# Own states of sources: scattered from the softmax stage and loaded plainly in the last one, instead of gathered there

**Profiler page.** One profiled execution on the slowest core, in us unless ns is written; L12 is line 12 of the kernel. 1 busy time (PEld: TensorE's weight loads), 2 busy tenths in 40 slices (PEclk: granted clock), 3 DMA queues, 4 the chain that ended last, 5 costly groups with the idle time before them and its releaser, 6 DMA issues.

```text
span 7743.2 us, 104616 instructions
## 1 busy us (share of the span) xinstructions
PE 5003.0 (65%) x26540; PEld 3469.4 (45%) x26540; DVE 4576.0 (59%) x8424; ACT 2756.6 (36%) x5600; POOL 4816.4 (62%) x4823
## 2 busy tenths in 40 slices
PE   0088788887787899999888899676666611111111
PEld 0055566665565677777544444344444410110110
DVE  8755577776666788888433333777777722222222
ACT  0044455554444344444222222566666600000000
POOL 0055466644554676666577776566666577777777
PEclk9999999998888899999999999777777755555555
DMA  0023466667887898888555554333333232222221
GB/s 15 18 78 87 122 196 196 197 195 179 215 222 207 218 256 251 252 251 252 149 150 152 152 152 139 96 96 95 93 96 96 80 65 65 66 66 64 66 66 56
DMA packets 871313, 1058.31 MB, mean 137 GB/s; under 512 B 144418, under 2 KB 505776, under 8 KB 871078
## 3 DMA queue, kind: packets, MB, share of 16 engines
q1 hardware_dynamic: 717578, 805.42, 33.9%
q0 software_dynamic: 153600, 251.49, 15.0%
HBM read 613.72 MB, written 454.66 MB: 138 GB/s over the span
## 4 chain that ended last, share of the span: by engine, by line
PE 27%; DVE 24%; issue 14%; POOL 14%; ACT 10%; DMA 6%; DVEq 3%; SPq 1%; ACTq 0%; POOLq 0%
PE bank L942 9%; POOL gat L645 6%; PE bank L844 5%; POOL xT L645 5%; DVE x L1662 4%; POOL out_rows L658 4%; DMA xT<-in_x_fm 3%; PE bank L928 3%; ACT x L1115 3%; DVE t L1723 2%; DVE ln3vr L1650 2%; PE bank L1035 2%; ACT mbuf L1085 2%; PE bank L931 2%; PE bank L898 2%
## 5 line engine op out<-in xcount | busy, mean ns | idle before, releaser
L844 PE MATMUL bank<-ident,gat 128*128 128x128 f32 x2400 | 464.2, 326 | 1422.2 <-DVE zT L1691 1315.9
L1085 ACT ACTIVATE mbuf<-t 128x512 f32<-128x512 f32 x500 | 315.3, 631 | 2123.5 <-DVE t L1903 1351.5
L844 PEld LDWEIGHTS bank<-ident,gat 128*128 128x128 f32 x2400 | 329.4, 170 | 1563.1 <-issue 1226.0
L942 PE MATMUL bank<-W2s,hT 128*128 128x128 f32 x6400 | 874.1, 293 | 0.0
L1672 DVE TENSOR_TENSOR gat<-gat,pays 128x512 f32<-128x512 f32 x400 | 272.8, 682 | 970.1 <-DMA gat<-X,pays 952.5
L942 PEld LDWEIGHTS bank<-W2s,hT 128*128 128x128 f32 x6400 | 795.1, 202 | 94.7 <-issue 94.7
L928 PE MATMUL bank<-x1T,W1x 128*128 128x512 f32 x1600 | 804.4, 616 | 24.4 <-ACT x1T L1077 16.3
L671 POOL DMA_INDIRECT pays<-PAY,s_q x400 | 378.8, 947 | 626.5 <-DMA PAY<-payl 338.1
L658 POOL DMA_INDIRECT out_rows<-x,d_out x400 | 455.5, 1139 | 381.3 <-ACT x L1115 284.5
L844 PE MATMUL bank<-ident,x 128*128 128x128 f32 x3200 | 506.9, 282 | 214.1 <-DVE x L1662 210.4
L645 POOL DMA_INDIRECT gat<-in_x_rows,pays x400 | 388.2, 970 | 379.9 <-PE bank L844 275.1
(11 more groups left out here) (342 smaller groups left out, 11926.5 us busy)
## 6 DMA issues: line engine op xcount, KB each, us to landing
X<-x SPq DMA_DIRECT2D x700, 256.0 KB, 3.7
fB<-row_s_same SPq DMA_DIRECT2D x400, 256.0 KB, 5.1
xT<-in_x_fm SPq DMA_DIRECT2D x200, 256.0 KB, 4.5
out_rows<-x SPq DMA_DIRECT2D x200, 256.0 KB
ffB<-rows_last_notlast SPq DMA_DIRECT2D x100, 512.0 KB
Z1T<-zT SPq DMA_DIRECT2D x100, 256.0 KB, 2.1
Z1E<-zE SPq DMA_DIRECT2D x100, 256.0 KB, 2.2
Z2T<-zT SPq DMA_DIRECT2D x100, 256.0 KB, 6.2
```

The lines of the kernel that those rows point to most:

```text
L844: mm = pe.transpose(dst[:, t, :], tiles[t], ident[:, :])
L942: mm = pe.matmul(bMLP[:, t, :], hT[h][s][:, t * P:(t + 1) * P], W2s[:, h, :], start=False, stop=h == HC - 1, skip_group_check=True)
L1085: act.activation(sq[k % 3][s % 2], [bT1, t2[s], bSK, t2[s]][k][:, :, :], ACT.Square).then_inc(S(f"squared{k}", s), 1)
```

**Old kernel.**

| what | value |
|---|---|
| time, median of 3 runs | 7743.24 us (7737.41 to 7751.43) |
| the profiled execution's own time | 7745.12 us |
| its span in the profile | 7743.2 us |
| busy share PE / DVE / ACT / POOL | 65% / 59% / 36% / 62% |
| granted TensorE clock, mean of the span | 0.83 |

**Computes.**

```python
x = LN(x + concat(x, A x, A A x, A A A x) @ W + b)        # (A x)[n] = sum over edges with src = n of weight * x[dst]
x = LN(x + mlp(x, sum/max/mean of edge attributes by dst, u) + x)
x = LN(x + softmax attention over the edges of each dst + x @ Wskip + bskip)
x = LN(x + (x + 3 * A x) / 4)
```

**Patch.** X3 is split into two tables: X3S with one row per sorted source position and X3D with one row per edge. The attention stage now also scatters its third-layer rows (`x3`) into X3S, at the position of the node among the sources, by a new index table `d_own`; rows of nodes that are no source, or that are not the last edge of their destination, get an index beyond the table and are skipped. `d_out` is now built from the sorted keys and skips, besides rows that are not the last of their destination, the rows of nodes that are sources too. The last stage no longer gathers `own`; SyncE's queue loads it from X3S in order. Two more tiles of keys are turned on TensorE, and the loads and the comparison that built `d_out` before are gone. Shortened:

```diff
-            "gathered2": ("scattered2", EI * 64),
+            "ld_own": ("ld_att", EI * 32), 
...
-        X3 = dram("X3", [2 * E_PAD, P])
+        X3S, X3D = dram("X3S", [E_PAD, P]), dram("X3D", [E_PAD, P])
...
-                  (source_store(2, X3, 0, "ln3_out", x3i), 5))
+                  (source_store(2, X3S, 0, "ln3_out", x3i), 5))
...
-                sp.dma_start(rows_at(X3, E_PAD, i * SL + s), x3[s]).then_inc(S("st_x3_", s), 16)
+                sp.dma_start(rows_at(X3D, 0, i * SL + s), x3[s]).then_inc(S("st_x3_", s), 16)
...
-            steps(sp, EI, (spmm_rows(3), 0))
+            all_slots(sp, "owned", EI * 64)
+
+            def own_load(i, s):
+                reuse(sp, "fin_scaled", s, i)
+                sp.dma_start(own[s][:, :, :], rows_at(X3S, 0, i * SL + s)).then_inc(S("ld_own", s), 16)
+
+            steps(sp, EI, (spmm_rows(3), 0), (own_load, 0))
...
             def att_gather(i, s):
                 at(pool, "turned", s, seq(3, i))
                 gather(X2, P, gat[s], cols(d_v, i * SL + s), S("gathered", s))
 
+            def own_scatter(i, s):
+                ready(pool, "ln3_out", s, x3i("att", i))
+                scatter(X3S, [x3[s][:, t, :] for t in range(T)], cols(d_own, i * SL + s), S("owned", s))
+
             def out_scatter(i, s):
                 ready(pool, "ln4_out", s, x4i("att", i))
                 scatter(out, [x4[s][:, t, :] for t in range(T)], cols(d_out, i * SL + s), S("scattered2", s))
 
-            steps(pool, EI, (att_gather, 0), (out_scatter, 6), unrolled=True)
+            steps(pool, EI, (att_gather, 0), (own_scatter, 6), (out_scatter, 6), unrolled=True)
...
             def fin_gather(i, s):
                 at(pool, "turned", s, seq(4, i))
-                gather(X3, P, gat[s], pay_cols(3, i * SL + s), S("gathered", s))
-                reuse(pool, "fin_scaled", s, i)
-                gather(X3, P, own[s], cols(s_v, i * SL + s), S("gathered2", s))
+                gather(X3D, P, gat[s], pay_cols(3, i * SL + s), S("gathered", s))
...
+            def x3_free(i, s):
+                reuse(act, "st_x3_", s, EI + i, 16)
+                reuse(act, "owned", s, i, 64)
+
+            def x4_free(i, s):
+                reuse(act, "scattered2", s, i, 64)
...
-                  (norm(2, x3, lambda i, s: reuse(act, "st_x3_", s, EI + i, 16)), 3),
-                  (norm(3, x4, lambda i, s: reuse(act, "scattered2", s, i, 64)), 3))
+                  (norm(2, x3, x3_free), 3), (norm(3, x4, x4_free), 3))
...
+            dve.tensor_scalar(ownA[:, :], hasd[:, 0:LF], -1.0, 1.0, ALU.mult, ALU.add)
...
-            dve.tensor_scalar(payl[:, :, 3], qlast[:, :], float(E_PAD), None, ALU.add).then_inc(S("payload"), 1)
+            dve.tensor_copy(payl[:, :, 3], qlast[:, :]).then_inc(S("payload"), 1)
...
-            dve.tensor_tensor(vA[:, :], vA[:, :], plast[:, :], ALU.add).then_inc(S("keys_sorted"), 1)
+            dve.tensor_tensor(vA[:, :], vA[:, :], plast[:, :], ALU.add)
+            dve.tensor_tensor(ownA[:, :], ownA[:, :], notlq[:, :], ALU.max)
+            dve.tensor_tensor(outA[:, :], hasd[:, 0:LF], notlq[:, :], ALU.max)
+            dve.drain()
+            dve.scalar_tensor_tensor(out=outA[:, :], in0=outA[:, :], scalar=float(BIG), in1=dA[:, :],
+                                     op0=ALU.mult, op1=ALU.add)
+            dve.scalar_tensor_tensor(out=ownA[:, :], in0=ownA[:, :], scalar=float(BIG), in1=y0,
+                                     op0=ALU.mult, op1=ALU.add).then_inc(S("keys_sorted"), 1)
             dve.tensor_copy(table(s_out), turned_rows(bIN)).then_inc(S("tables"), 1)
-            turned(rounds + 11)
+            turned(rounds + 13)
+            dve.tensor_scalar(table(d_own), turned_rows(bMLP), 1.0, None, ALU.subtract).then_inc(S("tables"), 1)
+            dve.tensor_copy(table(d_out), turned_rows(bSK)).then_inc(S("tables"), 1)
             dve.tensor_copy(table(d_x1), turned_rows(bH0)).then_inc(S("tables"), 1)
             dve.tensor_copy(table(s_v), turned_rows(bH1)).then_inc(S("tables"), 1)
...
-            dve.tensor_tensor(geq[:, :], gdst[:, :], gdn[:, :], ALU.is_equal)
...
-            dve.scalar_tensor_tensor(out=d_out[:, :], in0=geq[:, :], scalar=float(BIG), in1=gdst[:, :],
-                                     op0=ALU.mult, op1=ALU.add).then_inc(S("tables"), 1)
...
-                ready(dve, "gathered2", s, i, 64)
+                ready(dve, "ld_own", s, i, 16)
```

More of the change, by code:

```diff
@@ L102, in by_slot @@
         def by_slot(name):
-            return name.startswith(("ld_", "st_", "gathered", "scattered"))
+            return name.startswith(("ld_", "st_", "gathered", "scattered", "owned"))
         def S(name, s=""):
@@ L165, in gnn_kernel @@
         bias3 = sb("bias3", [3, 3, P], BF16)
-        s_q, s_src, s_v, s_out, d_x1, d_out = (sb(n, [P, EC], I32) for n in (
-            "s_q", "s_src", "s_v", "s_out", "d_x1", "d_out"))
+        s_q, s_src, s_v, s_out, d_x1, d_out, d_own = (sb(n, [P, EC], I32) for n in (
+            "s_q", "s_src", "s_v", "s_out", "d_x1", "d_out", "d_own"))
         d_v = s_src
@@ L198, in gnn_kernel @@
         ccol = early("ccol", [P, 1])
-        gdst, gdn = early("gdst", [P, EC], I32), early("gdn", [P, EC], I32)
-        geq = early("geq", [P, EC])
         ctmp = early("ctmp", [P, EC])
@@ L220, in gnn_kernel @@
         rowq, rowp = early("rowq", [1, P + 1]), early("rowp", [1, P + 1])
-        x1i, vA = early("x1i", [P, LF]), early("vA", [P, LF])
+        x1i, vA, ownA, outA = early("x1i", [P, LF]), early("vA", [P, LF]), mdiff, lp
         ends = early("ends", [1, 2])
@@ L298, in prepared @@
             eng.wait_ge(S("zeroed"), 32)
-            eng.wait_ge(S("tables"), 6)
+            eng.wait_ge(S("tables"), 7)
         PAY0, PAY1 = 5, 2
@@ L398, in _ @@
             sp.dma_start(dstn[:, :], dst_flat[2:E_PAD + 2].rearrange("(p c) -> p c", p=P)).then_inc(S("ld_prep"), 16)
-            for t, a in ((gdst, dst_g), (gdn, dnext_g)):
-                sp.dma_start(t[:, :], a).then_inc(S("ld_prep"), 16)
             for t, a in ((W0I[:, :, :], W0.rearrange("(k p) n -> p k n", p=P)),
@@ L738, in _ @@
             all_slots(pool, "st_x4", 16 * NI)
+            all_slots(pool, "st_x3_", EI * 16)
             pool.wait_ge(S("d_v"), 1)
@@ L824, in _ @@
             keys_turned(bH1, vA, RP)
-            pe.wait_ge(S("tables"), 6)
+            keys_turned(bMLP, ownA, RP)
+            keys_turned(bSK, outA, RP)
+            pe.wait_ge(S("tables"), 7)
             pe.wait_ge(S("W_ready"), 6 + HC)
@@ L1558, in _ @@
             dve.tensor_copy(payl[:, :, 2], y0).then_inc(S("payload"), 1)
-            dve.tensor_scalar(payl[:, :, 3], qlast[:, :], float(E_PAD), None, ALU.add).then_inc(S("payload"), 1)
+            dve.tensor_copy(payl[:, :, 3], qlast[:, :]).then_inc(S("payload"), 1)
             dve.drain()
             dve.tensor_tensor(x1i[:, :], x1i[:, :], dA[:, :], ALU.add)
-            dve.tensor_tensor(vA[:, :], vA[:, :], plast[:, :], ALU.add).then_inc(S("keys_sorted"), 1)
+            dve.tensor_tensor(vA[:, :], vA[:, :], plast[:, :], ALU.add)
[6 more added lines that the diff above has]
+                                     op0=ALU.mult, op1=ALU.add).then_inc(S("keys_sorted"), 1)
             dve.tensor_copy(table(s_out), turned_rows(bIN)).then_inc(S("tables"), 1)
-            turned(rounds + 11)
+            turned(rounds + 13)
+            dve.tensor_scalar(table(d_own), turned_rows(bMLP), 1.0, None, ALU.subtract).then_inc(S("tables"), 1)
+            dve.tensor_copy(table(d_out), turned_rows(bSK)).then_inc(S("tables"), 1)
             dve.tensor_copy(table(d_x1), turned_rows(bH0)).then_inc(S("tables"), 1)
             dve.tensor_copy(table(s_v), turned_rows(bH1)).then_inc(S("tables"), 1)
-            dve.wait_ge(S("ld_prep"), 80)
+            dve.wait_ge(S("ld_prep"), 48)
             dve.tensor_tensor(same[:, :], dstc[:, :], dstp[:, :], ALU.is_equal).then_inc(S("prep"), 1)
```

**Outcome.** Run time went down by 2.0%.

The changed kernel takes 7,587.51 us (median of 8 runs, 7,575.89 to 7,595.41) against 7,742.83 us before (8 runs): ratio 0.9797, 95% interval 0.9786 to 0.9808, so 155 us or 2.0% less. The profiled execution took 7,595.83 us, its span is 7,594.0 us.

The account below looks back on a forecast made before the run. GpSimd's indirect DMA issues were taken to bound the last stage and, after the change, the attention stage. -500 + 300 + 5 = -195 us gave about 7,550 us, range 7,465 to 7,645.

Parts of the forecast that it names:

- The last stage, forecast at -500 us: Last stage: dropping four own-state gathers at 1.248 us saves 5.0 us per group, about 500 us over 100 groups.
- twelve issues back to back: Last stage before the change: GpSimd's twelve indirect DMAs per 512 edges, busy time plus 0.3 us gaps, make 15.3 us.
- the work behind a gather: Last stage: normalised rows done 7.3 us after the group's last gather, within about 10.2 us left by issues and scatter lag.
- The attention stage, forecast at +300 us: Attention stage: four added scatters make GpSimd the bound, adding 2.4 to 3.5 us per group; 3.0 taken, or 300 us.
- The price of a scatter: Attention stage: four scatters of one kind cost GpSimd 5.2 us per group at the last stage's price, to 5.75 us.
- The tables, forecast at +5 us: Tables before the first stage: a few short added vector steps and turns cost an estimated 5 us.
- The way it could have become slower: ScalarE wait stays atop the scatter, last stage stops at 12.5 us per group: +575 against -280, about 8,040 us; slower: 0.09.

**Why the prediction was right.**

**The main cause.** GpSimd's issue time sets the pace of the last stage before and after, and of the attention stage after. The change takes four indirect DMAs per group of 512 edges out of the last stage, where each was paid in full, and puts four into the attention stage, where GpSimd had stood idle for 2.9 us per group waiting for ScalarE. That wait pays for a good half of the four new ones. The last stage lost 471 us (1,537.3 to 1,066.7), the attention stage gained 305 us (1,345.7 to 1,650.7), and the kernel got 155 us faster. With the new scatter left out the attention stage fell back to 1,351.7 us and the kernel was 302 us faster still; with the own states gathered again in the last stage that stage took 1,534.6 us.

**The last stage, forecast at -500 us.** The step was that twelve issues back to back make 15.3 us per group, that four of them at 1.248 us go, and that the work behind a gather is short enough not to become the bound. It holds: after, GpSimd waited for VectorE's finished rows only 7.7 us in the whole stage. The term was mis-sized by 29 us, as it measured -471. It assumed that the other eight issues keep their price. With the stage shorter, the steps of GpSimd and VectorE met differently, and every second group had a gather of 1.45 us in place of 0.94, held by a VectorE multiply with both operands in SBUF. With one of these operands moved to PSUM the stage lost 21 us, most of what was missing; the other 8 us stay open.

**The attention stage, forecast at +300 us.** The step was that GpSimd, 2.9 us short of being the bound, becomes it, with its own 15.5 to 16.6 us per group in place of a period of 13.1. It measured +305, and 16.4 us per group in the middle of the stage (from the 21st group's first gather to the 91st's). The sum over GpSimd's rows shows what it is made of: the scatter brings 402 us of work and 128 us of idle between issues; the idle time ahead of the output scatters falls by 260 us, from 381 to 122; the gathers take 74 us more, the output scatters 44 us less; that is 300 of the 305. The last two terms were not in the forecast. Together they add 30 us, so that +305 lies this close to +300 is in part luck. The timelines show what they are: issues that run long because they begin behind a VectorE instruction. Before, from 5000 to 6200 us, these were 68 output scatters, all behind a scan; after, from 5000 to 6500 us, they were 79 gathers behind scans, 42 output scatters, nearly all behind an element-wise instruction with both operands in SBUF, and 2 of the new scatters. The price of a scatter was taken as 1.30 to 1.44 us with its gap and is 1.32. It does not hang on the rows written: with all indices beyond the table the stage took 1,650.5 us.

**The tables, forecast at +5 us.** The first matmul behind the tables began at 378.48 us after and 372.93 before, 5.6 us. But the attention stage began 16.4 us later; the other 11 us lie in the stages between, whose instructions the change leaves as they were. GpSimd's pause ahead of the attention stage, where the change adds a wait for stores, is no longer than before (42.6 us against 44.5). Four other kernels, run on another chip and the same up to there but for the values of one table, began it at 4,878.9, 4,893.8, 4,900.2 and 4,911.7 us, a spread of 33 us, three times those 11, so one pair of profiles cannot say whether the change has a part in them. This stays open.

**The way it could have become slower.** It needed the wait for ScalarE to stay on top of the added scatter, and the last stage to stop at 12.5 us per group. GpSimd's waits for ScalarE fell to 7.7 us in the whole attention stage (6.5, 0.9 and 0.3). Before, it waited because its own work was shorter than the 13.1 us in which the other engines delivered a group; with 16.4 us of its own the rows are ready when it comes to them, and with the new scatter left out the waits came back (287.8 us). The last stage runs at 10.7 us per group.

Together: -470.6 + 305.0 + 16.4 = -149.2 us between the two profiles, -155 us between the medians, against the forecast of -195. The path was right; the forecast was about 40 us too good, some 20 of it from the held gathers of the last stage. The 5 us for the tables were an estimate from no row, and 5.6 were measured.

**What to carry to other kernels.**

When an engine that issues indirect DMAs sets the pace, count its issues per group stage by stage: an issue is worth its full price where that engine never waits, and only what exceeds its wait where it does, so the gain of a move is the difference of the two. The added scatter cost the same with some three in ten of its rows in range as with none (1,006 and 1,007 ns), so skipping rows by an index out of range freed no issuing time; what freed it was leaving out the instruction, or giving the transfer to a queue that loads in order. After such a move take the mean of the remaining instructions anew, since their phase against the other engines has changed.

**What the runs showed of the hardware.**

An indirect DMA that GpSimd starts shortly after VectorE has begun an instruction with two operands in SBUF is held until that instruction ends, and then takes 0.8 to 0.9 us more. In the last stage of the changed kernel a multiply ran from 6,706.05 to 6,706.74 us, and the gather that began at 6,706.13 ended at 6,707.58, 0.84 us behind it; with one operand in PSUM the same gather took 0.97 us. All 47 indirect DMAs that began 0.06 to 0.16 us behind this multiply in the last stage were held, and none of 46 with the operand in PSUM. In the attention stage of the changed kernel VectorE's two scans, with all operands in SBUF, lie so:

```profile
5520.16 1.30 DVE L1850 TENSOR_TENSOR_SCAN zT<-zin,zT,xT 128x512 f32<-128x512 f32 x1
5521.38 1.25 DVE L1852 TENSOR_TENSOR_SCAN zE<-zin,zE,ffB 128x512 f32<-128x512 f32 x1
```

and GpSimd's gathers beside them:

```profile
5520.20 0.99 POOL L647 DMA_INDIRECT gat<-X,s_src  x1 [0.30 <-issue]
5521.50 1.91 POOL L647 DMA_INDIRECT gat<-X,s_src  x1 [0.30 <-issue]
5523.72 0.94 POOL L647 DMA_INDIRECT gat<-X,s_src  x1 [0.30 <-issue]
```

The second gather began 0.12 us behind the second scan and ended at 5,523.41, 0.78 us after that scan's end at 5,522.63. The first began only 0.04 us behind the first scan and was not held; so small a lead does not tell which engine was first. For the attention stage this is read from the timeline and was not tried by itself.

The Trainium skill, page "SBUF — State Buffer", section "Who interferes with whom", states that a VectorE instruction with two SBUF inputs contends with a GpSimd instruction that reads SBUF, and that the order of issue decides which of the two is blocked. The long gathers agree, if an indirect DMA is such an instruction (its index table lies in SBUF): 1.45 us behind the multiply and 0.97 us without its second SBUF operand. For the other order the trace does not agree: in the last stage of the kernel before, 27 of the 100 multiplies began 0.10 to 0.48 us behind the start of an indirect DMA that was still running. Each took its usual 0.69 us and had been idle for at most 0.16 us before. One of them:

```profile
6876.46 1.00 POOL L658 DMA_INDIRECT out_rows<-x,s_out  x1 [0.30 <-issue]
6876.77 0.69 DVE L1662 TENSOR_TENSOR x<-t,ln4rs 128x512 f32<-128x512 f32 x1 [0.15 <-issue]
```
